# LN1's variance from a Gram matrix, chunk states with the values stationary, and LN2's rows turned whole, in a language-model tower on one core

## The chip, the cores and the metric

The kernel runs on one core of a Trainium2 chip (trn2). The metric is the device time of one execution in microseconds (us), lower is better. The core's engines work side by side and wait for one another by semaphores: TensorE (PE, with its weight loads shown apart as PEld), VectorE (DVE), ScalarE (ACT), GpSimd (POOL) and SyncE (SP), which issues most DMAs.

## What is computed

32 sequences of 512 token ids go through an embedding of rank 64, one retention-like attention layer and one feed-forward layer, each behind a layer norm and with a residual. Cut to what matters:

```
h  = embed_table[ids] @ proj_up.T                       # (32, 512, 64) -> (32, 512, 192)
x1 = (h - mean(h)) / sqrt(var(h) + 1e-5)                # LN1
Q, K = xpos(x1 @ Wq), xpos(x1 @ Wk)                     # 6 heads of 128
V    = x1 @ Wv                                          # 6 heads of 64
out  = (Q K^T / sqrt(128) * causal decay, row-normalised) V
g    = per head and sequence: (out - mean) / sqrt(var + 1e-5) * gn_w + gn_b
h   += (g * silu(x1 @ Wg)) @ Wo
x2 = LN2(h);  h += gelu(x2 @ fc1.T + b1) @ fc2.T + b2   # tokens 6..511 of each sequence
h[:, 0:6] += the better of two routed expert products   # six class tokens
```

## The kernel before

A sequence is cut into four chunks of 128 tokens, its six heads into three pairs (p = 0, 1, 2). The decay is folded into the rotary tables, so attention is linear between chunks: inside a chunk it is causal scores times values, and every earlier chunk enters through a state, the sum of K^T V over the chunks before. `key_values` (L848) makes these products for three chunks and two heads with the rotated keys `kr` stationary (128 columns of weights) and the 64 columns of `v` moving; DVE's `states` (L1168) sums them from chunk to chunk into `state`, and `outputs` (L868) uses them. In `outputs` the stationary operand has 64 columns (`v`, `state`) and the two heads of a pair write to partitions 0 to 63 and 64 to 127 of one bank.

Float32 precision with fast products is reached by splits: a tensor is cut into a high and a low part of type float32r. DVE's `split` (L1102) does it in two operations. LN2's normalised rows `x2` are split as tokens by 384 (`split_x2`, L1245), turned by PE in three blocks of 128 columns (`turn_x2`, L901) and copied by ACT (`x2_evac`, L644) into `x2_t`, which `hidden` (L911) multiplies. LN1's statistics come from h itself: PE forms the 512 x 192 rows of h once more (`h_for_statistics`, L767, eight matmuls), and DVE takes `bn_stats` of them (`layer_statistics`, L1114). The centring of LN1 is folded into the weights.

Every matmul of this part writes one of six PSUM banks, handed round in the fixed order `JOBS`; `take` (L297) waits until the use six jobs earlier has been read. Each engine's program is written out by hand in a `body(i, has_back, has_next)`, which works on sequence i together with the feed-forward of i-1 (back) and LN1 and the first projections of i+1 (next). Body 0 and body 31 stand apart, and a hardware loop runs bodies 1 to 30. ACT moves projections and scores' keys out of PSUM, swaps the halves of the rotated queries (`swap_halves`), and computes tanh and gelu; DVE does the rotary products, masks, gates and group norm; POOL adds the two rotary products and gathers embeddings. An engine runs its instructions in order, so an instruction that waits holds all behind it. Of group norm, `channel_statistics` (DVE) gives per-channel moments of a pair, `gn_moments` (PE, L884) averages them over a head, `head_moments` and `head_factors` (DVE) go on, with one reciprocal root on POOL.

## Time and profile before

| what | value |
|---|---|
| median of 3 runs | 1788.53 us (1787.06 to 1788.91) |
| the profiled execution | 1788.93 us, span 1787.1 us |
| PE busy | 1687.0 us, 94% |
| PE weight loads | 1510.5 us, 85% |
| DVE busy | 1368.9 us, 77% |
| ACT, POOL busy | 869.9 us (49%), 735.2 us (41%) |
| granted TensorE clock, mean | 0.987 |
| chain that ended last | PE 70%, DVE 18%, ACT 6%, issue 5% |
| set-up, bodies, end | to 45 us, 45 to about 1731 us, the last 56 us |

A busy share says how long an engine had at least one instruction in flight. Matmuls overlap: a record lasts about 0.27 us, while the next begins about 0.11 us later. What a matmul costs in a full stream is therefore read from the distance between starts, and not from its mean duration. A float32 matmul leaves two records, a float32r matmul and a transpose one; a count of x12 for products of keys and values is six matmuls. The profile drops digits from names, so `x_split` is `x2_split`, `x_t` is `x2_t`, `ln_st` stands for both layer norms.

### The profile page before, as it was taken

To read this page: it belongs to the slowest core of one execution; us is meant where nothing else is said; L and a number is where in the kernel's file an instruction comes from. 1 tells how busy PE (TensorE), PEld (TensorE's weight loads), DVE (VectorE), ACT (ScalarE), POOL (GpSimd) and SP (SyncE) were. 2 spreads that over 40 slices of the span, in tenths; PEclk is the share of its full clock that TensorE was granted. 3 is DMA by queue.
4 is the path that set the end of the run, shared out by engine and by line. 5 is a ranking of instruction groups with operands and counts; after the bars stand their busy time and mean duration, and the time that the engine had idled before them with its cause. 6 is when DMAs were issued, how large, how long until landed. Compare 5 with 4: busy or idle time off the path is not lost.

```text
span 1787.1 us, 38699 instructions
## 1 busy us (share of the span) xinstructions
PE 1687.0 (94%) x12640; PEld 1510.5 (85%) x12640; DVE 1368.9 (77%) x3295; ACT 869.9 (49%) x1586; POOL 735.2 (41%) x678
## 2 busy tenths in 40 slices
PE   6889999999999999999999999999999999999988
PEld 3778888888888888888888888988888888888877
DVE  3787787887778888777888877878887787787752
ACT  3354544555454455454455545445554544555533
POOL 1444443444443444444344444434444433444320
PEclk9799999999999999999999999999999999999999
DMA  7000000000000000000000000000000000000032
GB/s 209 4 4 12 12 9 11 7 8 12 12 12 9 8 11 8 12 12 11 10 7 12 8 12 12 10 11 7 8 11 12 12 9 7 9 11 12 9 120 78
DMA packets 45092, 34.40 MB, mean 19 GB/s; under 512 B 10320, under 2 KB 40976, under 8 KB 44880
## 3 DMA queue, kind: packets, MB, share of 16 engines
q1 hardware_dynamic: 40976, 29.94, 5.9%
q0 software_dynamic: 4096, 4.20, 1.3%
q8 instruction: 12, 0.20, 0.0%
q14 instruction: 8, 0.07, 0.0%
HBM read 21.24 MB, written 12.88 MB: 19 GB/s over the span
## 4 chain that ended last, share of the span: by engine, by line
PE 70%; DVE 18%; ACT 6%; issue 5%; DMA 1%; DVEq 0%; POOL 0%; ACTq 0%; POOLq 0%
PE resid L930 11%; PE ring L865 7%; PE resid L896 6%; PE ring L918 6%; PE ring L854 5%; PE ring L877 4%; PE ring L920 3%; PE ring L843 3%; PE ring L810 3%; PE ring L907 3%; DVE rot_c L1158 3%; ACT x L641 2%; PE ring L811 2%; DVE rot_s L1159 2%; PE ring L881 2%
## 5 line engine op out<-in xcount | busy, mean ns | idle before, releaser
L504 POOL TENSOR_TENSOR kr<-rot_c,rot_s 128x512 f32<-128x512 f32 x192 | 243.0, 1272 | 313.0 <-DVE rot_s L1154 312.9
L504 POOL TENSOR_TENSOR q_t<-rot_c,rot_s 128x512 f32<-128x512 f32 x192 | 244.4, 1273 | 303.7 <-DVE rot_s L1159 303.7
L930 PE MATMUL resid<-fc,hid 128*128 128x192 f32 x1536 | 286.3, 332 | 0.6 <-ACT hid L655 0.4
L930 PEld LDWEIGHTS resid<-fc,hid 128*128 128x128 f32 x1536 | 247.9, 190 | 17.8 <-ACT hid L655 9.8
L655 ACT ACTIVATE hid<-ring,fc_b 128x512 f32<-128x512 f32 x192 | 132.1, 688 | 163.8 <-PE ring L920 162.2
L1158 DVE TENSOR_TENSOR rot_c<-ring,cos_q 128x512 f32<-128x512 f32 x192 | 132.2, 688 | 103.1 <-ACT rot_s L616 100.4
L865 PE MATMUL ring<-q_t,k_t 128*128 128x128 f32 x1536 | 191.1, 278 | 0.0
L865 PEld LDWEIGHTS ring<-q_t,k_t 128*128 128x128 f32 x1536 | 184.2, 194 | 2.6
L606 ACT ACTIVATE k_t<-ring 128x512 f32<-128x512 f32 x192 | 104.5, 595 | 149.2 <-PE ring L843 149.2
L918 PE MATMUL ring<-x_t,fc_hi 128*128 128x512 f32 x576 | 176.0, 414 | 0.7 <-ACT x_t L649 0.7
L615 ACT ACTIVATE rot_s<-ring 64x512 f32<-64x512 f32 x192 | 114.1, 594 | 118.2 <-PE ring L811 113.5
L588 ACT ACTIVATE v<-ring 128x384 f32<-128x384 f32 x128 | 59.3, 489 | 198.7 <-PE ring L818 198.6
L896 PE MATMUL resid<-wo,att 128*128 128x192 f32 x768 | 151.3, 334 | 0.0
L854 PE MATMUL ring<-v,kr 128*128 128x64 f32 x1152 | 145.7, 277 | 0.0
L1190 DVE TENSOR_TENSOR probs<-ring,causal 128x512 f32<-128x512 f32 x192 | 126.3, 685 | 24.5 <-PE ring L865 20.5
L478 POOL DMA_INDIRECT emb<-in_table,ids x128 | 127.7, 997 | 39.8 <-issue 37.3
L854 PEld LDWEIGHTS ring<-v,kr 128*128 128x128 f32 x1152 | 140.0, 196 | 3.7
L877 PE MATMUL ring<-probs,v 128*64 128x128 f32 x1536 | 139.3, 278 | 0.0
L1152 DVE TENSOR_TENSOR rot_c<-ring,cos_k 128x512 f32<-128x512 f32 x192 | 132.1, 688 | 8.0 <-PE ring L807 5.7
L1159 DVE TENSOR_TENSOR rot_s<-rot_s,sin_q 128x512 f32<-128x512 f32 x192 | 134.9, 703 | 0.0
L1154 DVE TENSOR_TENSOR rot_s<-ring,sin_k 128x512 f32<-128x512 f32 x192 | 130.6, 680 | 0.0
L896 PEld LDWEIGHTS resid<-wo,att 128*128 128x128 f32 x768 | 127.9, 193 | 0.3 <-DVE att L1235 0.3
(149 smaller groups left out, 3576.6 us busy)
## 6 DMA issues: line engine op xcount, KB each, us to landing
out<-res SPq DMA_DIRECT2D x32, 192.0 KB, 2.0
out<-res SPq DMA_DIRECT2D x32, 96.0 KB
out<-res SPq DMA_DIRECT2D x32, 91.5 KB
emb<-in_table,ids POOLq DMA_INDIRECT x128
sin_q<-in_sin_t SPq DMA_DIRECT2D x6, 256.0 KB, 7.2
sin_k<-in_sin_t SPq DMA_DIRECT2D x3, 512.0 KB, 6.7
sin_k<-in_ain_t SPq DMA_DIRECT2D x4, 384.0 KB, 5.0
sin_q<-in_ain_t SPq DMA_DIRECT2D x4, 384.0 KB, 6.6
```

The source lines that it names most:

```text
L504: nc.gpsimd.tensor_tensor(o, rot_c[:, n % 3, :], rot_s[:, n % 3, :], ALU.add).then_inc(s_rot, 1)
L655: nc.scalar.activation(hid[:, m, :], back_bank(b, "hidden_ready", m)[:, :], ACT.Gelu, bias=fc1_b[:, m:m + 1])\
L854: last = mm(o[:, c * P + j * DV:c * P + (j + 1) * DV], kr[:, p, c, j, :], v[:, c, h * DV:(h + 1) * DV], start=True, stop=True)
L865: last = mm(o[:, at], k_t[:, p % 2, j, at], q_t[:, p, j, at], start=True, stop=True)
L877: last = mm(o[j * DV:(j + 1) * DV, at], v[:, c, h * DV:(h + 1) * DV], probs[:, p % 2, j, at], start=True, stop=c == 0)
L896: last = mm(hb[t // 2][:, (t % 2) * D:(t % 2 + 1) * D], att[:, m, t * P:(t + 1) * P], wo[:, m, :], start=False, stop=m == NP - 1, skip_gro ...
L918: mm(o[:, :], fc1_hi[:, c, at], x2_t[:, c, :], start=c == 0, stop=False)
L930: last = mm(hb[t // 2][:, (t % 2) * D:(t % 2 + 1) * D], hid[:, m, t * P:(t + 1) * P], fc2[:, m, :], start=False, stop=m == NF - 1, skip_gr ...
L1152: V.tensor_tensor(rot_c[:, n % 3, :].rearrange("p (g s d) -> p g s d", g=4, s=2), x, cos.unsqueeze(2).broadcast_to([P, 4, 2, HALF]), ALU.mult)
L1154: V.tensor_tensor(rot_s[:, n % 3, :].rearrange("p (g s d) -> p g s d", g=4, s=2), x[:, :, ::-1, :], sin, ALU.mult).then_inc(s_rotm, 1)
L1158: V.tensor_tensor(rot_c[:, n % 3, :], src[:, :], cos_q[:, p, e - 2, :], ALU.mult)
L1159: V.tensor_tensor(rot_s[:, n % 3, :], rot_s[:, n % 3, :], sin_q[:, p, e - 2, :], ALU.mult)\
```

## The change

Four edits are made together.

- **Chunk states.** `key_values` takes `v` (64 columns) as the stationary operand and 128 columns of `kr` as the moving one, the two heads on the two halves of the output's partitions. Its result is the product turned over. DVE's `state_sums` sums it as before into the new tile `sums`; PE turns it (`turn_states`, three transposes a pair) and ACT copies 128x384 into `state` (`state_evac`).
- **LN1's variance.** The set-up forms the 64x64 Gram matrix G of the centred projection, split in high and low. For each token e, e G is one matmul of 128 columns per chunk (`gram_products`, four in all), and DVE multiplies by e, sums along the row and scales. The embeddings are turned into one bank and copied in one ACT operation.
- **LN2's rows.** `x2` is turned as it is, in two blocks of 128 columns that overlap by 64; ACT copies the high part, DVE subtracts it from the bank for the low part (`low_x2`). DVE's split of 128x768 is gone.
- **Order.** The products of pairs 1 and 2 stand right behind `outputs` of the pair before; `gn_moments(1)` stands behind two products of the second layer; DVE's sums of the pairs are moved ahead accordingly.

On PE, in the loop, the end of `outputs` of pair 0 (L877, L881; in the changed kernel L907, L911) and what follows, before:

```order
L877 MATMUL ring<-probs,v 64x128 x2
L881 MATMUL ring<-q_t,state 64x128 x2
L297 ISA
L810 MATMUL ring<-norm_t,w_hi 128x512
L811 MATMUL ring<-norm_t,w_lo 128x512
L297 REGISTER_ALU
L918 MATMUL ring<-x_t,fc_hi 128x512 x3
L920 MATMUL ring<-x_t,fc_lo 128x512 x2
```

and in the changed kernel:

```order
L907 MATMUL ring<-probs,v 64x128 x2
L911 MATMUL ring<-q_t,state 64x128 x2
L876 MATMUL ring<-kr,v 64x128 x6
L831 MATMUL ring<-norm_t,w_hi 128x512
L832 MATMUL ring<-norm_t,w_lo 128x512
L943 REGISTER_ALU
L306 ISA
L947 MATMUL ring<-x_t,fc_hi 128x512 x3
L949 MATMUL ring<-x_t,fc_lo 128x512 x2
```

The products of pair 1 (L876) now stand between the outputs and the projection (L810, now L831).

On PE, behind `gn_moments(0)` (L889, now L919), turned keys (L843, now L864), products (L854) or turned sums (L885), then a chunk of the first layer (L918, now L947), before:

```order
L889 MATMUL ring<-gn_mv,head_mean 128x2
L297 REGISTER_ALU
L843 MATMUL ring<-ident,kr 128x128 x4
L297 ISA
L843 MATMUL ring<-ident,kr 128x128 x4
L297 REGISTER_ALU
L854 MATMUL ring<-v,kr 128x64 x6
L297 REGISTER_ALU
L918 MATMUL ring<-x_t,fc_hi 128x512 x3
```

and in the changed kernel:

```order
L919 MATMUL ring<-gn_mv,head_mean 128x2
L306 REGISTER_ALU
L864 MATMUL ring<-ident,kr 128x128 x4
L306 ISA
L864 MATMUL ring<-ident,kr 128x128 x4
L306 REGISTER_ALU
L885 MATMUL ring<-ident,sums 128x128 x3
L306 REGISTER_ALU
L947 MATMUL ring<-x_t,fc_hi 128x512 x3
```

Six float32 matmuls there have given way to three transposes.

On DVE, between the second product of the first query rotation of pair 1 and the group norm statistics of pair 0 (`gn_st`), before:

```order
L1159 TENSOR_TENSOR rot_s<-rot_s,sin_q 128x512
L1157 REGISTER_ALU
L1158 TENSOR_TENSOR rot_c<-ring,cos_q 128x512
L1159 TENSOR_TENSOR rot_s<-rot_s,sin_q 128x512
L1197 BN_STATS gn_st<-att 128x6
```

and in the changed kernel:

```order
L1203 TENSOR_TENSOR rot_s<-rot_s,sin_q 128x512
L1214 REGISTER_ALU
L1218 REGISTER_ALU
L1220 COPY sums<-ring 128x128
L1222 REGISTER_ALU
L1223 TENSOR_TENSOR sums<-ring,sums 128x128
L1222 REGISTER_ALU
L1223 TENSOR_TENSOR sums<-ring,sums 128x128
L1201 REGISTER_ALU
L1202 TENSOR_TENSOR rot_c<-ring,cos_q 128x512
L1203 TENSOR_TENSOR rot_s<-rot_s,sin_q 128x512
L1241 BN_STATS gn_st<-att 128x6
```

Three operations on the sums of pair 1, with their waits, now stand ahead of the second query's rotation. The diff, cut to its core:

```diff
     turned = [[("k_t_ready", 2 * p + j, 2 * NP, 0) for j in range(2)] for p in range(NP)]
-    states = [("state_steps", 3 * p + 2, 3 * NP, 0) for p in range(NP)]
+    sums = [("state_sums", 3 * p + 2, 3 * NP, 0) for p in range(NP)]
+    states = [("state_ready", p, NP, 0) for p in range(NP)]
     scores = [[("probs_ready", 2 * p + j, 2 * NP, 0) for j in range(2)] for p in range(NP)]
     outs = [("att_ready", p, NP, 0) for p in range(NP)]
-    jobs = [value(2), value(3), rotary(1, 0)] + turned[0] + [rotary(1, 1), states[0]]
-    jobs += scores[0] + [gate(0)] + [("x2_t_ready", c, 3, BACK) for c in range(3)] + [rotary(1, 2), outs[0]]
+    jobs = [value(2), value(3), rotary(1, 0)] + turned[0] + [rotary(1, 1), sums[0]]
+    jobs += scores[0] + [gate(0), states[0]] + [("x2_t_ready", c, 2, BACK) for c in range(2)] + [rotary(1, 2), outs[0], sums[1]]
     jobs += [rotary(1, 3), hidden(0), rotary(2, 0), hidden(1), gate(1), gn(0)] + turned[1] + [states[1]]
-    jobs += [hidden(2), rotary(2, 1)] + [("emb_t_ready", k, 2, NEXT) for k in range(2)] + [hidden(3)] + scores[1]
-    jobs += [gate(2)] + [("ln1_steps", k, 10, NEXT) for k in (1, 3)] + [hidden(4), rotary(2, 2), outs[1]]
+    jobs += [hidden(2), rotary(2, 1)] + [("emb_t_ready", 0, 1, NEXT)] + [hidden(3)] + scores[1]
+    jobs += [gate(2)] + [("ln1_steps", 0, 4, NEXT)] + [hidden(4), rotary(2, 2), outs[1], sums[2]]
     jobs += [hidden(5), rotary(2, 3), ("norm_t_ready", 0, 1, NEXT), gn(1), rotary(0, 0, NEXT)] + turned[2]
     jobs += [states[2], rotary(0, 1, NEXT)] + scores[2] + [rotary(0, 2, NEXT), rotary(0, 3, NEXT), outs[2], gn(2)]
     jobs += [value(0, NEXT), value(1, NEXT)]
...
@@ -550,15 +560,13 @@
 
                 if later(b):
                     act.wait_ge(s_keep, b)
-                for k in range(2):
-                    act.wait_ge(s_embT, 2 * b + k + 1)
-                    nc.scalar.activation(emb_t[:, k * 256:(k + 1) * 256], bank_of("emb_t_ready", k)[:, 0:256],
-                                         ACT.Copy).then_inc(s_embt, 1)
+                act.wait_ge(s_embT, b + 1)
+                nc.scalar.activation(emb_t[:, :], bank_of("emb_t_ready", 0)[:, :], ACT.Copy).then_inc(s_embt, 1)
 
...
+            def state_evac(i, p):
+
+                if p == 2:
+                    act.wait_ge(s_o, NP * i + 1)
+                elif later(i):
+                    act.wait_ge(s_o, NP * i - (0 if p == 0 else 1))
+                act.wait_ge(s_sumT, NP * i + p + 1)
+                nc.scalar.activation(state[:, p % 2, :, :].rearrange("p c f -> p (c f)"),
+                                     bank_of("state_ready", p)[:, 0:(NT - 1) * P], ACT.Copy).then_inc(s_state, 1)
+
             def att_evac(i, p):
...
             def x2_evac(b):
                 if later(b):
                     act.wait_ge(s_fc1, NF * b)
-                for c in range(3):
-                    act.wait_ge(s_x2T, 3 * b + c + 1)
-                    nc.scalar.activation(x2_t[:, c, :], back_bank(b, "x2_t_ready", c)[:, :], ACT.Copy).then_inc(s_x2t, 1)
+                for c, rows in ((0, slice(0, P)), (1, slice(D - P, P))):
+                    act.wait_ge(s_x2T, 2 * b + c + 1)
+                    nc.scalar.activation(x2_t[rows, c, :], back_bank(b, "x2_t_ready", c)[rows, :], ACT.Copy)\
+                        .then_inc(s_x2hi, 1)
...
-            def h_for_statistics(b):
-                for k in range(2):
-                    pe.wait_ge(s_embt, 2 * b + k + 1)
-                    o = take(pe, b - 1, "ln1_steps", 2 * k + 1)
-                    for t in (2 * k, 2 * k + 1):
-                        last = embed(o[:, (t % 2) * D:(t % 2 + 1) * D], emb_t, t, True)
-                    last.then_inc(s_hstat, 1)
+            def gram_products(b):
+
+                pe.wait_ge(s_embt, b + 1)
+                o = take(pe, b - 1, "ln1_steps", 0)
+                for t in range(NT):
+                    at = slice(t * P, (t + 1) * P)
+                    last = mm(o[:, at], emb_t[:, at], gram[:, :, :].rearrange("p s r -> p (s r)"), start=True, stop=True)
+                last.then_inc(s_hstat, 1)
 
...
@@ -845,15 +866,24 @@
 
             def key_values(i, p):
 
+                pe.wait_ge(s_rot, NE * NP * i + NE * p + 2)
                 if p == 0:
                     pe.wait_ge(s_v, NT * (i + 1))
-                o = take(pe, i, "state_steps", 3 * p + 2)
+                o = take(pe, i, "state_sums", 3 * p + 2)
                 for c in range(NT - 1):
                     for j in range(2):
                         h = 2 * p + j
-                        last = mm(o[:, c * P + j * DV:c * P + (j + 1) * DV], kr[:, p, c, j, :],
-                                  v[:, c, h * DV:(h + 1) * DV], start=True, stop=True)
+                        last = mm(o[j * DV:(j + 1) * DV, c * P:(c + 1) * P], v[:, c, h * DV:(h + 1) * DV], kr[:, p, c, j, :],
+                                  start=True, stop=True)
                 last.then_inc(s_kv, 1)
+
+            def turn_states(i, p):
+
+                pe.wait_ge(s_sum, 9 * i + 3 * p + 3)
+                o = take(pe, i, "state_ready", p)
+                for c in range(NT - 1):
+                    last = nc.tensor.transpose(o[:, c * P:(c + 1) * P], sums[:, p % 2, c, :], ident[:, :])
+                last.then_inc(s_sumT, 1)
 
             def scores(i, p, j):
...
                 pe.wait_ge(s_prob, 6 * i + 2 * p + 2)
-                pe.wait_ge(s_state, 9 * i + 3 * p + 3)
+                pe.wait_ge(s_state, NP * i + p + 1)
                 o = take(pe, i, "att_ready", p)
...
 
-                pe.wait_ge(s_x2s, 2 * (b + 1))
-                for c in range(3):
+                pe.wait_ge(s_x2, NT * (b + 1))
+                for c, at in ((0, slice(0, P)), (1, slice(D - P, D))):
                     o = take(pe, b + 1, "x2_t_ready", c)
                     for t in range(NT):
-                        last = nc.tensor.transpose(o[:, t * P:(t + 1) * P], x2_split[:, t, c * P:(c + 1) * P].bitcast(fp32),
-                                                   ident[:, :])
+                        last = nc.tensor.transpose(o[:, t * P:(t + 1) * P], x2[:, t, at], ident[:, :])
                     last.then_inc(s_x2T, 1)
...
                 project(i, 2, 3)
@@ -980,13 +1012,13 @@
                     turn_norm(i + 1)
                 if has_back:
                     second_layer(b, 0)
+                if has_back:
+                    second_layer(b, 1)
                 gn_moments(i, 1)
-                if has_back:
-                    second_layer(b, 1)
                 if has_next:
                     project(i + 1, 0, 0, NEXT)
                 turn_keys(i, 2)
-                key_values(i, 2)
+                turn_states(i, 2)
                 if has_next:
                     project(i + 1, 0, 1, NEXT)
                 scores(i, 2, 0)
@@ -1020,15 +1052,19 @@
...
 
             def statistics_ln1(b):
-                banks = [bank_of("ln1_steps", 1), bank_of("ln1_steps", 3)]
-                layer_statistics(b, ln1_st, ln1_mv, ln1_ve, s_ln1, banks, s_hstat)
+
+                dve.wait_ge(s_hstat, b + 1)
+                V.tensor_tensor(ln1_pr[:, :, :].rearrange("p t (s r) -> p t s r", s=2),
+                                bank_of("ln1_steps", 0)[:, :].rearrange("p (t s r) -> p t s r", t=NT, s=2),
+                                emb[:, :].rearrange("p (t r) -> p t r", t=NT).unsqueeze(2).broadcast_to([P, NT, 2, R]), ALU.mult)\
+                    .then_inc(s_ln1, 1)
+                dve.wait_ge(s_ln1, 4 * b + 1)
+                V.tensor_reduce(ln1_ss[:, :], ln1_pr[:, :, :], mybir.AxisListType.X, ALU.add).then_inc(s_ln1, 1)
+                dve.wait_ge(s_ln1, 4 * b + 2)
+                V.tensor_scalar(ln1_ve[:, :], ln1_ss[:, :], 1.0 / D, LN_EPS, ALU.mult, ALU.add).then_inc(s_ln1, 1)
 
             def normalise_embeddings(b):
...
 
-            def states(i, p):
+            def state_sums(i, p):
 
                 dve.wait_ge(s_kv, NP * i + p + 1)
                 if p == 2:
-                    dve.wait_ge(s_o, NP * i + 1)
+                    dve.wait_ge(s_sumT, NP * i + 1)
                 elif later(i):
-                    dve.wait_ge(s_o, NP * i - (0 if p == 0 else 1))
-                src = bank_of("state_steps", 3 * p + 2)
-                V.tensor_copy(state[:, p % 2, 0, :], src[:, 0:P]).then_inc(s_state, 1)
+                    dve.wait_ge(s_sumT, NP * i - (0 if p == 0 else 1))
+                src = bank_of("state_sums", 3 * p + 2)
+                V.tensor_copy(sums[:, p % 2, 0, :], src[:, 0:P]).then_inc(s_sum, 1)
                 for c in range(1, NT - 1):
-                    dve.wait_ge(s_state, 9 * i + 3 * p + c)
-                    V.tensor_tensor(state[:, p % 2, c, :], src[:, c * P:(c + 1) * P], state[:, p % 2, c - 1, :], ALU.add)\
-                        .then_inc(s_state, 1)
+                    dve.wait_ge(s_sum, 9 * i + 3 * p + c)
+                    V.tensor_tensor(sums[:, p % 2, c, :], src[:, c * P:(c + 1) * P], sums[:, p % 2, c - 1, :], ALU.add)\
...
 
-            def split_x2(b):
-                dve.wait_ge(s_x2, NT * (b + 1))
-                if later(b):
-                    dve.wait_ge(s_x2T, 3 * b)
-                split(x2_split[:, :, 0:D], x2_split[:, :, D:2 * D], x2[:, :, :], s_x2s, 2 * b)
+            def low_x2(b):
+
+                for c, rows, to in ((0, slice(0, P), (slice(0, P), 2)), (1, slice(D - P, P), (slice(0, D - P), 1))):
+                    dve.wait_ge(s_x2hi, 2 * b + c + 1)
+                    V.tensor_tensor(x2_t[to[0], to[1], :], back_bank(b, "x2_t_ready", c)[rows, :], x2_t[rows, c, :].bitcast(fp32),
+                                    ALU.subtract).then_inc(s_x2t, 1)
 
...
@@ -1263,12 +1308,13 @@
                 if has_back:
                     shift_ln2(b)
                 rotary(i, 1, 1)
-                if has_back:
-                    split_x2(b)
-                states(i, 0)
+                state_sums(i, 0)
                 mask(i, 0)
                 gate_product(i, 0)
+                if has_back:
+                    low_x2(b)
                 rotary(i, 1, 2)
+                state_sums(i, 1)
                 rotary(i, 1, 3)
                 channel_statistics(i, 0)
```

## Rows read from the trace of the kernel before

**Rows 1.** The page, busy time of each engine over the span.

```profile
PE 1687.0 (94%) x12640; PEld 1510.5 (85%) x12640; DVE 1368.9 (77%) x3295; ACT 869.9 (49%) x1586; POOL 735.2 (41%) x678
```

**Rows 2.** One stretch of the windows: us, busy (instructions) by engine, PEclk, DMA.

```profile
102.00:1682.80 1580.80, 1524.82 (x11582) 1372.47 (x11581) 1261.48 (x3030) 794.69 (x1441) 687.93 (x630) 1.00 0.04 10
```

**Rows 3.** Instructions on the tile emb_keep: count, ns min/median/max, first and last start.

```profile
L562 ACT ACTIVATE emb_keep<-emb_t x32: 621/630/633, 44.8 to 1682.8; 128x512 fp32r<-128x512 f32 x32
```

**Rows 4.** The waits of PE: line waited, for what, us in total, times, longest.

```profile
PE ring L889 <- DVE gn_mv L1201: 44.2, 64, 3.8
PE ring L907 <- DVE x_split L1106: 28.3, 32, 6.2
```

**Rows 5.** Timeline of one loop body (start us, us, engine, line): products of pairs 0, 1.

```profile
893.37 1.45 PE L854 MATMUL ring<-v,kr 128*128 128x64 f32 x12
894.66 2.00 PE L865 MATMUL ring<-q_t,k_t 128*128 128x128 f32 x16
907.65 1.55 PE L854 MATMUL ring<-v,kr 128*128 128x64 f32 x12
909.01 0.95 PE L918 MATMUL ring<-x_t,fc_hi 128*128 128x512 f32 x3
```

**Rows 6.** Timeline, the outputs of pair 1 and what follows.

```profile
917.18 0.66 PE L877 MATMUL ring<-probs,v 128*64 128x128 f32 x8
918.54 0.39 PE L881 MATMUL ring<-q_t,state 128*64 128x128 f32 x4
918.86 0.95 PE L918 MATMUL ring<-x_t,fc_hi 128*128 128x512 f32 x3
```

**Rows 7.** Timeline, turned keys of pair 2, and h for statistics; what follows each.

```profile
925.92 1.03 PE L843 MATMUL ring<-ident,kr 128*128 128x128 f32 x8
926.79 1.45 PE L854 MATMUL ring<-v,kr 128*128 128x64 f32 x12
914.57 0.25 PE L764 MATMUL ring<-up_hi,emb_t 128*128 128x192 f32 x1
915.44 0.89 PE L918 MATMUL ring<-x_t,fc_hi 128*128 128x512 f32 x3
```

**Rows 8.** Timeline, LN2's normalised rows, from their split to the projection behind.

```profile
895.66 1.14 DVE L1104 CAST x_split<-x 128x768 fp32r<-128x768 f32 x1 [0.65 <-ACT x L641]
896.73 0.40 PE L825 MATMUL ring<-norm_t,w_lo 128*128 128x512 f32 x1
897.85 1.53 PE L907 MATMUL ring<-ident,x_split 128*128 128x128 f32 x12 [0.72 <-DVE x_split L1106]
899.29 0.50 PE L810 MATMUL ring<-norm_t,w_hi 128*128 128x512 f32 x1
```

**Rows 9.** Timeline, the projection of pair 1's second query, and gn_moments(0).

```profile
901.66 0.50 PE L810 MATMUL ring<-norm_t,w_hi 128*128 128x512 f32 x1
906.45 0.38 PE L889 MATMUL ring<-gn_mv,head_mean 128*128 128x2 f32 x2 [0.79 <-DVE gn_mv L1201]
```

**Rows 10.** Timeline behind gn_moments(0): POOL, DVE and PE.

```profile
907.75 1.27 POOL L504 TENSOR_TENSOR kr<-rot_c,rot_s 128x512 f32<-128x512 f32 x1 [1.38 <-DVE rot_s L1154]
907.89 1.15 DVE L1212 SCALAR_TENSOR_TENSOR gn_ve<-gn_hm,gn_sq 128x1 f32<-128x1 f32 x1
908.97 0.68 DVE L1165 SCALAR_TENSOR_TENSOR gate<-gate,ring 128x512 f32<-128x512 f32 x1
910.26 0.28 PE L806 MATMUL ring<-w_hi,norm_t 128*128 128x256 f32 x1
```

**Rows 11.** Groups of instructions by line and form: busy us, mean ns.

```profile
L588 ACT ACTIVATE v<-ring 128x384 f32<-128x384 f32 x128 | 59.3, 489 | 198.7 <-PE ring L818 198.6
L1190 DVE TENSOR_TENSOR probs<-ring,causal 128x512 f32<-128x512 f32 x192 | 126.3, 685 | 24.5 <-PE ring L865 20.5
```

**Rows 12.** Timeline after the last body: LN2's split and turn.

```profile
1736.56 0.56 DVE L1104 CAST x_split<-x 128x768 fp32r<-128x768 f32 x1 [1.86 <-ACT x L641]
1738.17 2.82 PE L907 MATMUL ring<-ident,x_split 128*128 128x128 f32 x12 [6.16 <-DVE x_split L1106]
```

87 lines of the change are left out of this document (53 added, 34 removed).

## The prediction, written before the changed kernel was run

> **What bounds the kernel now.** I read the page first: PE is busy 94% of the span, its weight loads 85%, DVE 77%, ACT and POOL under half [rows 1]. Then the windows over the middle: from 102.0 to 1682.8 us PE is busy 1524.8 of 1580.8 us, 96.5%, at a granted clock of 1.00, which is the upper of its two levels, 2.4 GHz [rows 2]. The same ACT copy starts once per sequence, at 44.8 us first, and the loop's bodies run between these two marks: 1580.8 us for 30 bodies, 52.7 us each [rows 2, 3]. Then the waits of PE. Only two recur in every body: the group norm moments wait for DVE (44.2 us in 64 waits), and the turning of x2 waits for DVE's split (28.3 us in 32, one of 6.2 us after the last body) [rows 4]. So a body is PE's stream of some 50 us, plus about 2 us in which DVE is late. What shortens PE's stream is gained unless DVE, 80% busy there (1261.5 of 1580.8 us) [rows 2], becomes late by as much.
>
> **PE's stream, body by body.** Costs are distances between starts.
>
> Products of keys and values. Before, six float32 matmuls (12 records) of pair 0 take 894.66 - 893.37 = 1.29 us, and of pair 1 909.01 - 907.65 = 1.36; with pair 2 at 1.29 that is 3.94 us [rows 5]. 12 records at 0.11 us each is the same as scores' with 128 moving columns, so the 128 columns of weights set it and not the 64 that move. The new form, 64 columns of weights, 128 moving, heads on both halves of the partitions, is just what `outputs` does. There 24 records go in 918.54 - 917.18 = 1.36 us, 0.057 each [rows 6]. So 12 take 0.68 and three pairs 2.04 us. Entering and leaving this form: the block of 28 records lasts 918.86 - 917.18 = 1.68 us, against 28 x 0.057 = 1.59, so 0.1 us [rows 6]. Pairs 1 and 2 stand right behind an `outputs` and share its entry and exit; pair 0 pays it, 0.1, at most 0.2. New: 2.14. Gain 1.80 us. It is bounded below by 0.1 (if the halves do not overlap when `kr` moves: 36 x 0.109 = 3.9 us).
>
> The page "TensorEngine Tiling (Array Packing)" of the Trainium skill, under Key Properties, says that changing the tiling mode drains TensorE. By that rule alone, without regard to where the products stand, each of the three pairs would pay; the sum would be 0.2 us a body, or 6 us in all, later than mine. The trace agrees that there is a price, 0.1 us a block.
>
> Turned sums. Eight transposes of keys take 926.79 - 925.92 = 0.87 us [rows 7]; nine, three for each pair, cost 0.98 us. Nothing hides them: they are on the full engine.
>
> Statistics. Eight matmuls on h take 915.44 - 914.57 = 0.87 us although 192 columns move [rows 7], again 0.11 each. Four with 128 columns have the same weights: 0.44. Gain 0.43. Bounds: half a weight load each would gain 0.65; double, 0.
>
> x2. Twelve transposes take 899.29 - 897.85 = 1.44 us, 0.12 each [rows 8]; eight give back 0.48.
>
> PE's stream: 1.80 - 0.98 + 0.43 + 0.48 = 1.73 us shorter.
>
> **Waits.** The split of x2 is 1.14 us, and a second operation, ending at 897.8 us; PE then starts within 0.05 us after 0.72 of idleness [rows 8]. Its mean without the last is (28.3 - 6.2)/31 = 0.71 us [rows 4]. Now x2 is turned straight from ACT's result, finished before DVE's cast began at 895.66, while PE has the scores and gate to do until about 896.3. Gain 0.7 us. What is late next there is `outputs`: its masks are moved forward too, since the split stood ahead of them in DVE's queue. The low parts, taken from a 128x512 bank like the mask (685 ns) [rows 11], twice 0.69 us, come behind ACT's two copies; the first hidden chunk needs them, with the outputs, 0.7 us of products and a projection on PE in between. Hidden; uncovered it would cost up to 1.4.
>
> `gn_moments(0)`: before, 906.45 - 901.66 = 4.8 us behind the projection of pair 1's second query, with 0.79 of idle PE [rows 9]. That chain (ACT's swap, DVE's rotation and statistics) does not change. DVE's sums of pair 1, three operations of 0.3 us, are new ahead of it, but run while ACT swaps. This wait stays, as does the one at `gn_moments(2)`.
>
> New: behind `gn_moments(0)`, the projection (2,1) needs its bank from DVE's gate product, which ends at 908.97 + 0.68 = 909.65, 3.2 us behind the moments. PE's work up to it was 910.26 - 906.45 = 3.8 us [rows 10]. With products of 1.36 out and three transposes of 0.33 in, it is 2.8 us: a new wait of 0.45 with the hand-over. Bounds: 0, and 1.4 if DVE gains nothing elsewhere. Other places become tight: the embeddings' transposes right behind (DVE's split), the last gelu before the second layer, and `gn_moments(1)`, now later, which holds rotation (0,0) and with it the bank of the last scores. The trace shows no such wait; 0, and 0.69 each as at the moments (44.2/64) [rows 4], are the ends. I take 0.3 together, near the low end, since each lacks 0.1 to 0.2 us by the rows' spacing.
>
> ACT gains three copies of 128x384 (489 ns as for `v`) [rows 11], 1.5 us a body, and loses one full copy of x2. At half busy it hides them, provided the copy of pair 0's state, ahead of x2's in its queue, is done before `outputs`: it starts about 2 us ahead. Queued behind it are the swaps. DVE: the split goes, two products of 0.69 come, four `bn_stats` with their aggregates give way to a product, a reduction (0.55 to 0.7, as a 128x512 operation) and a scaling: about 1 us less in all.
>
> **Sum.** A body: 1.73 + 0.7 - 0.45 - 0.3 = 1.7 us. 30 bodies: 51 us. Body 0 has no feed-forward: 1.80 - 0.98 + 0.43 = 1.2, of which I count 0.5, as it waits for loads. Body 31: 1.80 - 0.98 + 0.48 + 0.7 = 2.0. After it the chain runs through x2's split, cast to turn 1738.17 - 1736.56 = 1.6 us [rows 12]; the low parts come in later, but a third copy goes, so I count 1.0. The Gram matrix is made while the embeddings are still on their way: 0. In all 54.5 us from the profiled execution's 1788.9 (span 1787.1 and 1.8 around it): 1734. The median of the runs shown is 0.4 lower, which changes nothing.
>
> **Rivals.**
> A. DVE is not late: DVE's tiny group norm operation of 1.15 us, ending with POOL's 1.27 us addition [rows 10], is let go when the two no longer meet, and the new waits are 0; the moments' wait shrinks as well. 0.75 to 1 us more a body: 1705 to 1712. For it: DVE gets lighter. Against: that place keeps its neighbours. "GPSIMD Engine Reference" of the Trainium skill, section Key points, has POOL and DVE contend where a DVE instruction reads two SBUF inputs. The held one does read two; by that rule the new sums, one input from PSUM, are never held.
> B. DVE's queue becomes the bound in more places, 1 us more of waits a body: 1764. For: PE gives it 1.7 us less time per body, at 80%.
> C. The halves do not overlap with `kr` moving: 1.8 us a body gone, some 0.3 of waits back. 1780 to 1787. Against: [rows 6].
> D. Slower: a lap through three queues. DVE's sums(1) wait for products behind outputs(0), these for ACT's copy of state 0, it for the transposes, these for sums(0); rotation (1,3) and the moments wait behind sums(1). It decides once outputs(0) is over 1.7 us later than PE's own stream brings it. At 2 us it gives 30 x 0.3: 1797. Against: scores, gate and x2 lie between, over 3 us of PE work for 2 us of lap.
>
> **Chances.** Forecast (1722 to 1748) 0.50, A 0.18, B 0.20, C 0.05, D 0.07. The range of 8 in 10 takes in most of A and up to B: 1711 to 1766. About 0.2% (3.6 us) is what can be told from no change: faster 0.89, same 0.04, slower 0.07.
>
> **What would show it.** The starts of 12 records L876 and the next must lie 0.7 us apart (C: 1.3). Turned x2 must have no wait for DVE. A wait of some 0.5 us at L827 for the gate's bank shows the step on DVE; waits of over 1 us there, B; none, A. The moments' waits should stay near 44 us. A body should take 51.0 us. The forecast is wrong if PE's busy time falls by less than 40 us, or its idle time grows by over 20.

## The result, and the profile after

The changed kernel takes 1705.49 us (median of 4 runs, 1705.06 to 1707.57), the kernel before 1788.72 us beside it (1787.06 to 1789.89): ratio 0.9538, 95% interval 0.9521 to 0.9554. It is faster, by 83 us; 1734 was forecast with 1711 as the lower end, so the time lies outside the range, where rival A had it (1705 to 1712). The page of the changed kernel, busy times by engine, then the chain that ended last:

```profile
PE 1617.2 (95%) x12676; PEld 1439.7 (84%) x12676; DVE 1331.4 (78%) x3105; ACT 888.2 (52%) x1618; POOL 732.7 (43%) x678
PE 75%; DVE 15%; issue 5%; ACT 4%; DMA 1%; POOL 0%; DVEq 0%; ACTq 0%; POOLq 0%
```

PE's busy time fell by 69.8 us [rows 1], and DVE's by 37.5. The marks of the bodies (the copy on ACT, as in [rows 3]), its second start, the windows between those marks, and PE's waits:

```profile
L570 ACT ACTIVATE emb_keep<-emb_t x32: 621/632/636, 45.0 to 1605.0; 128x512 fp32r<-128x512 f32 x32
96.92 0.62 ACT L570 ACTIVATE emb_keep<-emb_t 128x512 fp32r<-128x512 f32 x1
102.00:1604.97 1502.97, 1460.92 (x11586) 1310.08 (x11583) 1221.63 (x2838) 809.46 (x1465) 684.24 (x629) 1.00 0.04 11
PE ring L919 <- DVE gn_mv L1245: 46.9, 64, 3.4
PE ring L937 <- ACT x L659: 4.6, 1, 4.6
PE ring L827 <- DVE gate L1209: 1.7, 2, 1.3
```

Before, a loop body took 52.69 us; now (1604.97 - 96.92)/30 = 50.27. That is 2.42 a body, 72.7 us in all. Body 0 took 57.2 (44.8 to 102.05) and takes 51.9: 5.3 us. From the last mark to the end it was 104.3 and is 100.7: 3.6 us. With 0.2 us lost in the set-up the spans differ by 81.4 us. The wait for DVE's split of x2 [rows 4] is gone; one wait of 4.6 us, for ACT, is left after the last body. The wait that was forecast at L827 is not there. PE is 97.2% busy in the loop.

The places of the prediction, in one body after (start, us, engine, line). First the products of pair 0 and what follows, the turning of x2 and what follows, and the products of pair 1:

```profile
853.60 0.88 PE L876 MATMUL ring<-kr,v 128*64 128x128 f32 x12
854.40 2.05 PE L895 MATMUL ring<-q_t,k_t 128*128 128x128 f32 x16
857.09 1.04 PE L937 MATMUL ring<-ident,x 128*128 128x128 f32 x8
857.88 0.48 PE L831 MATMUL ring<-norm_t,w_hi 128*128 128x512 f32 x1
860.11 0.83 PE L876 MATMUL ring<-kr,v 128*64 128x128 f32 x12
860.86 0.51 PE L831 MATMUL ring<-norm_t,w_hi 128*128 128x512 f32 x1
```

The products take 0.80 and 0.75 us instead of 1.29 and 1.36 [rows 5], the turned x2 0.79 instead of 1.44, without a wait [rows 8]. Then the place behind `gn_moments(0)`, which answers to [rows 9, 10]:

```profile
865.75 0.38 PE L919 MATMUL ring<-gn_mv,head_mean 128*128 128x2 f32 x2 [0.89 <-DVE gn_mv L1245]
867.11 0.16 DVE L1256 SCALAR_TENSOR_TENSOR gn_ve<-gn_hm,gn_sq 128x1 f32<-128x1 f32 x1
867.15 1.29 POOL L514 TENSOR_TENSOR kr<-rot_c,rot_s 128x512 f32<-128x512 f32 x1 [1.55 <-PE ring L864]
867.19 0.68 DVE L1209 SCALAR_TENSOR_TENSOR gate<-gate,ring 128x512 f32<-128x512 f32 x1
867.78 0.80 DVE L1140 CAST emb_split<-emb 128x256 fp32r<-128x256 f32 x1
868.41 0.28 PE L827 MATMUL ring<-w_hi,norm_t 128*128 128x256 f32 x1
868.77 0.28 PE L828 MATMUL ring<-w_lo,norm_t 128*128 128x256 f32 x1
869.18 0.65 PE L778 MATMUL ring<-ident,emb_split 128*128 128x128 f32 x4
```

Before, the sum `gn_ve` began 0.14 us behind POOL's rotation and took 1.15 us, until the rotation ended. Now it begins 0.04 us ahead of it and takes 0.16. So the gate's product ends at 867.87, before PE asks for its bank at 868.41. The operation held instead is the CAST of the embeddings: it takes 0.80 us instead of 0.28 and ends at 868.58, just behind the rotation (868.44). PE needs its result: the transposes of L778 start 0.41 us behind the last matmul of the projection (L828) instead of 0.12.

### The profile page after: what moved, and what is told of

Same layout as the page of the kernel before. It is cut to its first block, busy times and chain, and to the rows that moved or that the text cites. A ratio compares the mean times of both kernels' runs of the same rounds, so it can differ in the third digit from the quotient of the medians.

```text
span 1705.7 us, 38440 instructions
## 1 busy us (share of the span) xinstructions
PE 1617.2 (95%) x12676; PEld 1439.7 (84%) x12676; DVE 1331.4 (78%) x3105; ACT 888.2 (52%) x1618; POOL 732.7 (43%) x678
## 4 chain that ended last, share of the span: by engine, by line
PE 75%; DVE 15%; issue 5%; ACT 4%; DMA 1%; POOL 0%; DVEq 0%; ACTq 0%; POOLq 0%
PE resid L959 12%; PE ring L895 10%; PE resid L926 7%; PE ring L947 5%; PE ring L876 4%; PE ring L907 4%; PE ring L864 3%; PE ring L831 3%; PE ring L949 3%; DVE rot_c L1202 3%; PE ring L832 3%; DVE rot_s L1203 2%; PE ring L911 2%; DVE gn_st L1241 2%; ACT rot_s L624 2%
## 5 line engine op out<-in xcount | busy, mean ns | idle before, releaser
L959 PE MATMUL resid<-fc,hid 128*128 128x192 f32 x1536 | 279.4, 331 | 0.7 <-ACT hid L674 0.4
L947 PE MATMUL ring<-x_t,fc_hi 128*128 128x512 f32 x576 | 176.8, 415 | 1.4 <-DVE x_t L1293 1.4
L487 POOL DMA_INDIRECT emb<-in_table,ids x128 | 124.0, 969 | 39.7 <-issue 37.2
L907 PE MATMUL ring<-probs,v 128*64 128x128 f32 x1536 | 137.8, 279 | 1.7 <-DVE probs L1234 1.4
L949 PE MATMUL ring<-x_t,fc_lo 128*128 128x512 f32 x384 | 120.1, 394 | 0.0
L907 PEld LDWEIGHTS ring<-probs,v 128*64 128x64 f32 x1536 | 88.6, 137 | 36.7 <-issue 34.9
```

The lines of the kernel that those rows point to most:

```text
L907: last = mm(o[j * DV:(j + 1) * DV, at], v[:, c, h * DV:(h + 1) * DV], probs[:, p % 2, j, at], start=True, stop=c == 0)
L947: mm(o[:, :], fc1_hi[:, c, at], x2_t[:, c, :], start=c == 0, stop=False)
L949: last = mm(o[:, :], fc1_lo[:, c, at], x2_t[:, c, :], start=False, stop=c == 1)
L959: last = mm(hb[t // 2][:, (t % 2) * D:(t % 2 + 1) * D], hid[:, m, t * P:(t + 1) * P], fc2[:, m, :], start=False, stop=m == NF - 1, skip_gr ...
```

## Experiments: which edit brought what

The kernels of a series ran on one chip beside the kernel before, whose medians were 1786.76 us in the first series (one edit undone, halves in turn), 1786.72 in the second (one edit alone, work on a constant), 1788.33 in the third (products apart, moments) and 1789.48 in the last. Ratios are to these.

**One edit undone.** Four kernels, each the changed one with a part put back; for the first two the inverse of the diff shown ahead, with its banks (in `stats_undone` the embeddings keep their one bank):

```diff
 # stats_undone
-    jobs += [gate(2)] + [("ln1_steps", 0, 4, NEXT)] + ...
+    jobs += [gate(2)] + [("ln1_steps", k, 10, NEXT) for k in (1, 3)] + ...
 # x2_undone
-    ... [("x2_t_ready", c, 2, BACK) for c in range(2)] + ...
+    ... [("x2_t_ready", c, 3, BACK) for c in range(3)] + ...
```

> The changed kernel with LN1's statistics as before (h once more by eight matmuls of 192 columns, bn_stats), all else changed. Theory S (each edit is worth what it takes out of PE's stream of starts, plus the wait it removes): 0.47 us a body, 15 us in all: 1720 us. Theory D (DVE's lighter load pays: with bn_stats back, DVE is late at the gate's bank and at the turned norm): waits of 1 us a body appear at these places, 1750 us.

> The changed kernel with LN2's rows split by DVE and turned in three blocks, all else changed. S: twelve transposes cost 0.65 us more with the restart, and the wait for the split returns with its full distance of starts, 0.90 us, not the 0.71 that the waits view gives: 1.55 us a body, 48 us, and 1 us at the end: about 1754 us. If 0.71 was the right price: 1744 or less. D: more, as mask and outputs come later behind the split and the gate's bank with them: over 1765.

Measured: 1806.86 us (ratio 1.0119, 1.0086 to 1.0153) and 1844.51 us (1.0329, 1.0295 to 1.0363), both slower than the kernel before and far above every figure expected. The longest wait that is new in each:

```profile
PE ring L779 <- DVE rot_s L1190: 58.4, 31, 2.2
```

```profile
PE ring L885 <- DVE sums L1224: 61.8, 31, 2.0
```

Neither wait exists in the changed kernel or in the one before, but they are not of one kind. The table of banks is padded to a multiple of six with idle slots in its middle. In both kernels five of them stood side by side, so that the two users around them shared a bank. In `stats_undone` these are the rotation of pair 2's second key and the turned embeddings, and the wait of 58.4 us is this one: the kernel measured my padding and says nothing of the edit.

In `x2_undone` the padding has another wait, for the gelu of the hidden chunk that shares the bank. The wait of 61.8 us stands at the turned sums of pair 0, which DVE forms behind its split. In one body, with a window of the clock behind it:

```profile
PE ring L827 <- ACT hid L674: 24.1, 31, 0.8
867.51 1.22 DVE L1141 CAST x_split<-x 128x768 fp32r<-128x768 f32 x1 [0.66 <-ACT x L660]
868.76 0.96 DVE L1143 TENSOR_TENSOR x_split<-x,x_split 128x768 fp32r<-128x768 f32 x1
869.64 0.28 DVE L1221 COPY sums<-ring 128x128 f32<-128x128 f32 x1
870.63 0.86 PE L885 MATMUL ring<-ident,sums 128*128 128x128 f32 x3 [2.00 <-DVE sums L1224]
870.60:874.00 3.40, 3.37 (x16) 3.37 (x17) 1.76 (x3) 1.69 (x3) 2.16 (x3) 0.52 0.10 19
```

The sums start when the split ends (869.64), and PE idles 2.00 us for them, where the split had cost it 0.72 in the kernel before; the granted clock is then 0.52 in the mean of 3.4 us. Of the 4.3 us a body by which this kernel's loop is longer than the changed one's, 3.8 lie between the gate's projection and the outputs by the distances of starts, and about 1 at the padding's place (the embeddings behind it give 0.3 back). So this run does speak of the edits: with the split left in place, the turned sums wait behind it, and the new form of the states would have cost more than it saves. This kernel's body takes 54.57 us, some 53.6 without the padding's wait (an estimate, 54.57 less about 1), against 52.17 for stats_alone below, which has the split and the old states. The edits of x2 and of the states are not independent.

**States undone.** `key_values` as before, sums by DVE straight into `state`, no `turn_states`, the order of before, and without POOL's second wait, which comes below. One line of its table:

```diff
-    jobs = [value(2), value(3), rotary(1, 0)] + turned[0] + [rotary(1, 1), sums[0]]
+    jobs = [value(2), value(3), rotary(1, 0)] + turned[0] + [rotary(1, 1), states[0]]
```

> The changed kernel with the products, sums and order of before (kr stationary, no turned sums), statistics and x2 changed. S: products 1.65 us a body back, turned sums 0.85 out: 0.80 us a body, 26 us, plus 3 us if body 0's TensorE clock falls to its lower level longer again: 1731 to 1735. D: the products behind gn_moments(0) give DVE cover again, so less than 20 us: under 1725.

Measured: 1750.69 us (0.9799, 0.9767 to 0.9832). This table too has idle slots side by side, three, and a wait at the turned embeddings, whose bank DVE's sums have not read yet:

```profile
PE ring L761 <- DVE state L1194: 9.3, 30, 0.3
```

**One edit alone.** The kernel before with one or two edits, and idle slots spread over places where PE works long without a new bank:

```diff
+    for mark in [('gn_steps', 6)]:          # x2_alone; 2 such in stats_alone, 3 in x2_and_stats
+        jobs.insert(next(k for k, j in enumerate(jobs) if j[:2] == mark), IDLE)
```

> The kernel before with the second residual turned as it is (two transposed blocks and the low half taken from the bank) as its only edit. A body then asks for 59 banks and one slot of the table is left idle, placed behind a long stretch that uses no new bank. By the distances of starts in the two traces, the edit is worth 0.65 us a body in transposes and 0.90 us a body in the wait for DVE's split, together 1.55 us, so 46.5 us over 30 loop bodies and about 1 us at the end: 1739 to 1742 us from 1787. Rival, the padded tables were not what made the two undone kernels slow, and the edit by itself brings less than the sum says: 1755 us or more. By my prediction's own terms (0.48 and 0.71 us a body) it would be 1751.

> The kernel before with the variance of the first layer norm from the Gram matrix and the embeddings turned in one bank as its only edit; two slots of the table of banks are left idle, apart from each other. By starts in the two traces: 0.47 us a body gained in the statistics' matrix products, 0.30 us lost where TensorE now waits once for all four turned embeddings, so between 0.17 and 0.47 us a body: 5 to 14 us, 1773 to 1782 us. Rival, DVE's longer product and reduction (690 ns each) push the second layer's moments later, which PE waits for: no gain or slower, 1787 or more.

> Both edits, chunk states left as in the kernel before: the same work as the kernel states_undone (1750.7 us), with the three idle slots of the table of banks spread instead of side by side. If the two edits add up and the states' part is the remaining third, 0.8 us a body (1.65 gained in products, 0.85 lost in turned sums), it takes 1705 + 24 = 1729 us, up to 1741 by the 0.3 us wait of a body that the other table showed being all there is to it. Rival, the idle slots cost nothing in that kernel: 1750 again, and the states' part is worth 1.5 us a body.

| kernel | us | ratio, interval | loop body | body 0, clock of 45 to 102 us |
|---|---|---|---|---|
| before | 1786.72 | | 52.69 | 57.2, 0.76 |
| x2_alone | 1739.29 | 0.9741 (0.9720 to 0.9763) | 51.13 | 54.1, 0.82 |
| stats_alone | 1773.49 | 0.9920 (0.9895 to 0.9946) | 52.17 | 56.8, 0.73 |
| x2_and_stats | 1725.57 | 0.9650 (0.9621 to 0.9679) | 50.63 | 58.7, 0.74 |
| states_undone | 1750.69 | 0.9799 (0.9767 to 0.9832) | 51.43 | 60.1, 0.71 |
| changed | 1705.49 | 0.9538 (0.9521 to 0.9554) | 50.27 | 51.9, 0.91 |

The bodies are from the marks of each profiled execution. On the kernel before, the x2 edit is worth 1.56 us a body, the statistics 0.52, both together 2.06: these two add up. What remains for the states, once x2 is changed, is 50.63 - 50.27 = 0.36 us a body, 11 us of the 20 between x2_and_stats and the changed kernel. The rest is body 0 and the set-up. x2_and_stats and states_undone do the same work, and the 0.8 us a body between them comes with the place of the idle slots: x2_and_stats has no wait at the turned embeddings.

**Halves in turn.** The changed kernel with the loops of the states' products exchanged, so that all three chunks of one half of the partitions come before the other half:

```diff
-                for c in range(NT - 1):
-                    for j in range(2):
+                for j in range(2):
+                    for c in range(NT - 1):
```

> The changed kernel with the two heads of the products one after the other (three chunks of one head, then three of the other) instead of in alternation. S: the halves of the array work at the same time only when they alternate: 12 records take 1.3 instead of 0.75 us, 0.55 x 3 x 32 = 53 us more: 1758 us. Rival W (64 columns of weights in place of 128 are what pays, whatever the order): 1705 to 1707 us.

Measured: 1729.74 us (0.9684, 0.9653 to 0.9715). The products of pair 0 in its trace:

```profile
864.07 1.15 PE L876 MATMUL ring<-kr,v 128*64 128x128 f32 x12
865.14 2.05 PE L895 MATMUL ring<-q_t,k_t 128*128 128x128 f32 x16
```

1.07 us instead of 0.80. So the order is worth 0.27 us a pair; the loop body is 50.95, 0.68 longer. Neither side was met: halves in turn cost 0.09 us a record in the mean, where alternation costs 0.06 and the old form 0.11. The single starts tell more: the first two and the last two steps from record to record are 0.11 to 0.16 us, as in the old form, and only the seven between them, where the second half's records come, are 0.05 in the mean. So 64 columns of weights by themselves save nothing that the trace shows; what pays is that both halves have work.

**One more entry.** The products of pair 2 moved behind `hidden(5)`:

```diff
-                key_values(i, 2)
                 if has_back:
                     hidden(b, 5)
+                key_values(i, 2)
```

> The changed kernel with the states' products of the third pair of heads placed behind the fourth hidden tile's matrix products instead of directly behind the outputs' block, so that these 64-column products are entered and left one time more in a body. The second pair cost 0.76 us where it stands and the first, entered from other work, 0.80 (the three before: 1.36, 1.26, 1.29). If an entry and an exit together cost 0.1 to 0.2 us: 3 to 6 us more, 1709 to 1712. Rival, nothing is paid for entering: 1705 to 1706.

Measured: 1718.87 us (0.9603, 0.9570 to 0.9637); the loop body 50.56, 0.29 more. Both sides are exceeded. The trace from the outputs' last records on:

```profile
882.62 0.39 PE L911 MATMUL ring<-q_t,state 128*64 128x128 f32 x4
882.94 0.97 PE L947 MATMUL ring<-x_t,fc_hi 128*128 128x512 f32 x3
883.75 0.62 PE L949 MATMUL ring<-x_t,fc_lo 128*128 128x512 f32 x2
884.30 0.88 PE L876 MATMUL ring<-kr,v 128*64 128x128 f32 x12
885.10 0.50 PE L831 MATMUL ring<-norm_t,w_hi 128*128 128x512 f32 x1
885.44 0.40 PE L832 MATMUL ring<-norm_t,w_lo 128*128 128x512 f32 x1
```

Against the same places of the changed kernel, the last four records of the outputs take 0.32 instead of 0.22, the first layer's chunk ahead of the products 1.36 instead of 1.25, the products 0.80 instead of 0.76, and the first projection behind them 0.34 instead of 0.23. So one more entry and exit costs 0.35 us in this body and 0.29 in the loop's mean, in steps of about 0.1 at three places and 0.04 at the fourth. "TensorEngine Tiling (Array Packing)" of the Trainium skill, Key Properties, has TensorE drain at a change of the tiling mode; by this trace a way in and a way out are 0.3 us, where I had 0.1 to 0.2.

## Experiments: the clock in body 0

Body 0 gained 5.3 us where I had counted 0.5. In the kernel before, PE waits 3.56 us for the first moments there, and afterwards the granted clock is 0.50, the lower level of 1.2 GHz. The matmul that ends the wait, and two windows:

```profile
61.53 0.58 PE L889 MATMUL ring<-gn_mv,head_mean 128*128 128x2 f32 x2 [3.56 <-DVE gn_mv L1201]
62.00:70.00 8.00, 8.00 (x39) 8.00 (x40) 5.94 (x17) 2.64 (x5) 2.75 (x3) 0.50 0.00 0
45.00:102.00 57.00, 45.39 (x292) 41.76 (x291) 43.02 (x91) 19.18 (x34) 23.93 (x22) 0.76 0.02 3
```

To test it, PE was given work on a constant ahead of these waits, in body 0 of the kernel before alone:

```diff
+                keep_busy(i, 34)        # 34, 18, 34 transposes of ident into a free bank, where i is 0
                 gn_moments(i, 0)
```

> The kernel before, with 34, 18 and 34 transposes of a constant tile into a free bank put on TensorE ahead of its three waits for moments, in the first body only. In the kernel before the granted clock is 0.50 in three stretches of this body, each behind one of these waits (3.6, 1.9 and 3.8 us idle); in the changed kernel it falls once. If the clock is what made the first body 5.3 us shorter in the changed kernel, this one takes 5 to 10 us off the whole, and the mean granted clock of 45 to 102 us rises from 0.76 to 0.9 or more: 1778 to 1782. Rival, the body is bound by DVE's chain and not by TensorE's rate: 1787, no change, or a few us slower by the added transposes.

Measured: 1781.52 us (0.9975, 0.9957 to 0.9994). Its windows:

```profile
62.00:70.00 8.00, 7.11 (x57) 6.33 (x55) 7.57 (x19) 2.97 (x6) 3.14 (x3) 1.00 0.00 1
45.00:102.00 57.00, 51.04 (x422) 46.76 (x423) 47.66 (x106) 24.12 (x46) 27.17 (x25) 0.97 0.02 4
```

Body 0 takes 49.7 us instead of 57.2, and the loop body is unchanged at 52.65 (52.69). So TensorE's rate bounded body 0, and added work took 7.5 us off it between the two profiled executions. The whole moved 5.2 us by the medians, and that is the safer figure: the clock differs between executions of one kernel too. The 13 of the kernel before in this series go from 1779.93 us at a mean clock of 0.991 to 1793.62 at 0.985; the ten with the added work from 1776.90 at 0.996 to 1785.69 at 0.992, and the profiled one was among their fastest (1778.88). In the changed kernel the same stretch has a mean of 0.91:

```profile
45.00:102.00 57.00, 41.48 (x325) 36.01 (x327) 46.48 (x98) 23.12 (x43) 25.20 (x23) 0.91 0.02 4
```

Its wait of 3.10 us there, shorter than 3.56, is still followed by 0.50, but the later ones (1.90 and 3.40) are not; in the kernel before all three (3.56, 1.90 and 3.79) are. In the other kernels body 0 is long where this mean is low (60.1 at 0.71 in states_undone, 53.3 at 0.82 in products2_apart, 51.05 at 0.91 in moments2_later). Why a wait of 1.90 us is followed by the lower level in one kernel and not in another I have not settled. Nor is it shown how much of the 5.3 us belongs to the edits: in moments0_later, below, which differs from the changed kernel by one exchange, body 0 took 56.6 us at 0.76 in the profiled execution.

## Experiments: the waits around the moments

**The first moments later.** In the changed kernel PE idles 0.89 us a body ahead of `gn_moments(0)`. First, that step behind the turned keys; then also the third moments' step behind the first two output projections; then both with the work on a constant in body 0.

```diff
-                gn_moments(i, 0)
                 turn_keys(i, 1)
+                gn_moments(i, 0)
...
-                gn_moments(i, 2)
                 out_project(i, 0, (0, 1))
+                gn_moments(i, 2)
```

> The changed kernel with the sums of the first moments asked for behind the turning of the second pair's keys instead of ahead of it. TensorE now idles 0.89 us a body in front of the projection behind these moments, because DVE's square of the normed rows comes late; with 0.27 us of turned keys and 0.3 us of turned sums between, DVE has that time. If the idle time is a plain wait for DVE's chain: 0.3 to 0.9 us a body, 9 to 26 us: 1680 to 1697. Rival, TensorE's wait moves on to the next operation that DVE's chain feeds (the projection or the states' sums), because DVE itself is late: 1703 to 1708.

> As the kernel with the first moments' sums later, and the third moments' sums put behind the first two output projections as well, whose wait in front (some 0.55 us a body) they would fill. Both waits filled: a further 5 to 15 us, 1665 to 1690. Rival, the second layer's end is bound by DVE: no further gain, or up to 5 us slower, since outputs come later to GpSimd's copy.

> As the last one, and in the first body alone 34, 18 and 34 transposes of a constant ahead of its three waits for moments, as in the kernel before with them (1781.5 against 1786.7 there). In the changed kernel the first body ran at 0.91 of the clock in the mean and fell to half only once, so less is to be had: 1 to 3 us below the same kernel without them; rival, with the clock nearly full already the added work only costs: 0 to 2 us above it.

Measured: 1709.22 us (0.9553, 0.9521 to 0.9586), 1700.07 (0.9509, 0.9476 to 0.9541) and 1701.04 (0.9513, 0.9480 to 0.9546). Waits of the first:

```profile
PE ring L885 <- DVE rot_s L1198: 24.1, 32, 1.0
PE ring L919 <- DVE gn_mv L1245: 17.5, 34, 3.8
```

The rival held: the wait for the moments falls by 29.4 us, and a new one of 24.1 stands at the turned sums, whose bank DVE's rotation has not read yet. The loop body is 50.22, 0.05 less, and the whole is not faster (1709.22 against 1705.49); DVE's chain is what is late, and moving its consumer moves the wait. The second move gained 9 us more, within the 5 to 15 expected of it, but the total stayed far above the 1665 to 1690 named. The third kernel's added work brought nothing: its clock of 45 to 102 us was 0.94 against 0.91 without it.

**The third moments alone.** To part the two moves:

```diff
-                gn_moments(i, 2)
                 out_project(i, 0, (0, 1))
+                gn_moments(i, 2)
```

> The changed kernel with the third moments' sums behind the first two output projections, and the first moments where they are. The loop body of the kernel with both moves was 0.29 us shorter than the changed one's, that with the first moments alone 0.05 us: so 0.24 us a body from this move, 7 us: 1698. Rival, the two moves work only together: 1705.

Measured: 1698.36 us (0.9482, 0.9455 to 0.9509), loop body 50.02. Its wait:

```profile
PE ring L919 <- DVE gn_mv L1245: 37.1, 34, 3.1
```

It fell from 46.9 in 64 waits to 37.1 in 34, and nothing took its place. By the medians this kernel is 7 us faster than the changed one (0.25 us a body), and its interval does not touch that of the changed kernel.

## Experiments: the wait that did not come

The held operations point to something that stands in the changed kernel and that the diff ahead leaves out, a second wait on POOL ahead of a pair's first rotation, long satisfied when it is asked:

```diff
                 if e == 0 and later(i):
                     pool.wait_ge(s_kv, NP * (i - 1) + p + 1)
+                    pool.wait_ge(s_T, 2 * NP * (i - 1) + 2 * p + 2)
```

The edits of three kernels:

```diff
 # one_pool_wait: the changed kernel
-                    pool.wait_ge(s_kv, NP * (i - 1) + p + 1)
-                    pool.wait_ge(s_T, 2 * NP * (i - 1) + 2 * p + 2)
+                    if p == 0:
+                        pool.wait_ge(s_kv, NP * (i - 1) + p + 1)
+                    else:
+                        pool.wait_ge(s_T, 2 * NP * (i - 1) + 2 * p + 2)
 # root_first: the changed kernel
-                rotate(i, 2, 0)
                 rsqrt_gn(i, 0)
+                rotate(i, 2, 0)
```

`one_pool_wait` keeps, for each pair, only the wait that TensorE satisfies last. `x2_stats_second_wait` is x2_and_stats with the added line.

> The changed kernel with one wait instead of two on GpSimd ahead of the first rotation of a pair: for the states' products alone for the first pair, for the turned keys alone for the others (TensorE does the other of the two before, so no order is lost). Theory: the second wait, though long satisfied, starts the rotation 0.15 us later, and that is why DVE's small sum behind the first moments slips in ahead of it (0.16 us) and is not held until it ends (1.15). With one wait that sum's group mean returns from 159 ns to about 460, the CAST of the embeddings from 783 to about 280, the gate's product comes about 1 us later, and TensorE waits for its bank and for the split embeddings: 0.4 to 0.6 us a body more, 1717 to 1724 us. Rival, a wait less costs nothing and changes nothing: 1705, group means as in the changed kernel.

> The kernel with both other edits and the states as before (1725.6 us), plus the second wait on GpSimd ahead of the first rotation of a pair, as the changed kernel has it. Theory: the means of DVE's small sum (468 ns) and of the CAST of the embeddings (281) change places with 159 and 780 though nothing of TensorE's or DVE's work is touched. TensorE waits for neither product there, so the time moves by less than 5 us: 1721 to 1730. Rival, the held operation follows from the new states' sums on DVE: group means stay as they are.

> The changed kernel with GpSimd taking the reciprocal root of the first moments ahead of the rotation of the third pair's first keys instead of behind it, so that the rotation starts some 0.7 us later. Theory: the sum is not held (159 ns), the CAST of the embeddings runs in 280 instead of 783 ns, and its 0.3 to 0.4 us wait in front of the turned embeddings goes: 9 to 12 us less, 1693 to 1697, if the subtraction behind it (426 ns) isn't held in its place. Rival, the subtraction is held instead, or the later rotation delays DVE's next one: 1705 or more, up to 1720.

Measured: 1722.41 us (0.9613, 0.9585 to 0.9641), 1727.86 (0.9650, 0.9626 to 0.9673) and 1719.74 (0.9607, 0.9581 to 0.9632). With one wait, its timeline and PE's wait:

```profile
874.78 1.28 POOL L516 TENSOR_TENSOR kr<-rot_c,rot_s 128x512 f32<-128x512 f32 x1 [1.38 <-DVE rot_s L1200]
874.91 1.17 DVE L1258 SCALAR_TENSOR_TENSOR gn_ve<-gn_hm,gn_sq 128x1 f32<-128x1 f32 x1
876.00 0.68 DVE L1211 SCALAR_TENSOR_TENSOR gate<-gate,ring 128x512 f32<-128x512 f32 x1
876.73 0.39 PE L829 MATMUL ring<-w_hi,norm_t 128*128 128x256 f32 x1 [0.35 <-DVE gate L1211]
PE ring L829 <- DVE gate L1211: 12.1, 31, 1.3
```

A wait less made the kernel 17 us slower by the medians, 14 of them in the loop, whose body is 0.47 us longer. The wait for the gate's bank is there: the two steps around it take 0.62 us more by starts, in the mean, and the embeddings, whose CAST is no longer held (280 ns), give 0.12 back. In x2_and_stats with the second wait the held operations change as well (groups: busy us, mean ns):

```profile
L1112 DVE CAST emb_split<-emb 128x256 fp32r<-128x256 f32 x32 | 23.4, 733 | 2.8 <-DMA emb<-in_table,ids 2.8
L1228 DVE SCALAR_TENSOR_TENSOR gn_ve<-gn_hm,gn_sq 128x1 f32<-128x1 f32 x96 | 15.3, 159 | 3.3
```

They were 281 and 468 ns, with nothing else touched, and the loop body stays at 50.62 against 50.63: there PE waits for neither. So the second wait decides which DVE operation is held. Whether PE feels it depends on the rest: with the states' new form it does. With the root first, the subtraction behind the CAST is held in its place:

```profile
L1142 DVE TENSOR_TENSOR emb_split<-emb,emb_split 128x256 fp32r<-128x256 f32 x32 | 43.6, 1363 | 1.1
```

426 ns had been its mean; the loop body is 0.39 us longer. The rival held: the hold cannot be moved away by this, only on.

## Why the prediction was wrong

The loop body was to gain 1.7 us and gained 2.42, 22 us of the 27 missed in the profiled execution. Body 0 makes 4.8 more. Two steps of the sum for a body carry the miss: the new wait of 0.45 for the gate's bank, which did not come, and the x2 edit, counted 0.38 too low. The other terms were off by 0.15 and less and add up to about -0.1.

- **Products.** The mechanism was right, the size off by 0.15. The new ones take 0.80 + 0.75 + 0.76 = 2.31 us in the body shown, against 2.14 forecast, and the old ones 3.91. The outputs ahead of two of them lose their own exit, 0.1 each; pair 0's entry costs 0.09 ahead of it and its exit 0.06 in the scores. 1.65 a body came instead of 1.80.
- **Turned sums.** 0.33, 0.27 and 0.25: 0.85, where 0.98 was counted.
- **Statistics.** Forecast 0.43, by starts 0.47, alone 0.52. The step held.
- **x2.** This step was mis-sized most. I took 0.12 us for each of four transposes and 0.7 for the wait, 1.18 in all; alone it brought 1.56. The transposes gave 1.44 - 0.79 = 0.65 instead of 0.48. Their starts are 0.11 us apart in both kernels; but before, the second came 0.17 behind the first, and the projection 0.19 behind the last, where it is 0.03 now. And the wait's cost is not the idle time that the view lists. From the gate's projection to the work behind it (then x2, now the turned sums) it was 896.41 to 897.85, 1.44 us, and is 856.21 to 856.76, 0.55: 0.9, where 0.72 was listed.
- **The gate's bank.** The step "that place keeps its neighbours" failed, and with it the case against rival A. Where the second wait on POOL is taken off, the wait comes, and costs 0.62 us against 0.45 forecast. What I overlooked is this second wait: it had no place in the sum, and it starts POOL's rotation later, 0.33 us behind DVE's product in the median instead of 0.16, and so behind `gn_ve`. A's mechanism held here, but the moments' wait did not shrink as it also had it: 0.89 instead of 0.79 us.
- **Other small waits.** I took 0.3. There are 0.35, at the embeddings' transposes, behind the held CAST. With 0.1 at the moments the states' part nets 1.65 - 0.85 - 0.35 - 0.1 = 0.35, which is what the one-edit kernels left for it (0.36). Without POOL's second wait it would have been nothing (the loop body is then 50.74, against 50.63), and with DVE's split of x2 left in place a loss.
- **Body 0.** I had 0.5 for it "as it waits for loads". It was bound by the lower clock behind its waits, and it ran at 0.91 instead of 0.76. Why the clock stayed up is open, and what of the 5.3 us would come again in another execution is not shown.
- **The end.** 3.0 forecast for body 31 and the tail, 3.6 came.

The rule of the "GPSIMD Engine Reference" of the Trainium skill, Key points, as the prediction took it, held for the new sums: with one input from PSUM they were not held (means of 280 and 291 ns). But the prediction took half of the rule, which also names DVE instructions in a 2-port performance mode. The CAST that is held now reads one SBUF tile only (783 ns in the mean, 280 before); which mode it ran in no run here shows. "SBUF — State Buffer" of the Trainium skill, SBUF: two separate sides, says more: the shared pair is an exclusive lock, whichever of the two starts first has it for the whole instruction. The traces agree: 1.17 us behind a rotation begun 0.13 us earlier, 0.16 us when begun 0.04 us ahead. Read beside [rows 10], it would have told me to ask which of the two starts first after the change, down to a tenth of a microsecond.
